# Scores before the output-weight product in the second attention, other waits for four roundings, and another form of the Newton step, in an eight-core chain of five blocks

## What was changed

On TensorE the second attention's scores go ahead of the product of tokens and `mo`, with one group of zeros between; two folds move from ahead of the turned probabilities to between their halves and to between the two output products. On ScalarE the rounding of the first four heads' matrices (`high_scores(0)`) moves to ahead of the copy of the turned tokens, and that of the other four to ahead of the q copy; the copy of U2 moves to VectorE, behind the row minima. On VectorE the rests of the first four heads (`rest_scores(0)`) come ahead of its q copy. The Newton step y0 * (1.5 + t1 * y0 * y0) becomes y0 * (1.5 + y0 * (y0 * t1)), whose last factor y0 is multiplied in with the normalising itself (two scalar operands); for the group normalisation gamma goes into the centring instead of into the scale. The declarations of `root`, `gy` and `rstd` are left out of the diff.

```diff
...
@@ -602,25 +602,28 @@
             for c in range(NCH):
                 pe.wait_ge((x2_act, x2_dve)[c], 1)
                 pe.matmul(PS[:, Q2_BANK[c], 0:P], a8[:, :], x2[:, P * c:P * c + P], start=True, stop=True).then_inc(q2_ready, 1)
+            keep_clock(1, U2_BANK)
+            for c in range(NCH):
+                pe.wait_ge((q2_act, q2_dve)[c], 1)
+                pe.matmul(PS[:, S2_BANK[c], 0:T], q2[:, P * c:P * c + P], x2[:, :], start=True, stop=True).then_inc(s2_ready, 1)
             pe.wait_ge(mo_ready, 1)
             for k in range(NCH):
                 i = pe.matmul(PS[:, U2_BANK, (C + 1) * k:(C + 1) * k + C + 1], x2[:, P * k:P * k + P], mo[:, L2HEAD, :], start=True, stop=True)
             i.then_inc(u2_ready, 1)
-            for c in range(NCH):
-                pe.wait_ge((q2_act, q2_dve)[c], 1)
-                pe.matmul(PS[:, S2_BANK[c], 0:T], q2[:, P * c:P * c + P], x2[:, :], start=True, stop=True).then_inc(s2_ready, 1)
 
             pe.wait_ge(tok_copied, 2)
             pe.wait_ge(alo_done, 1)
-            fold_out(1)
-            fold_out(2)
-            for c in range(NCH):
+            for c in range(NCH):
+                if c == 1:
+                    fold_out(1)
                 pe.wait_ge(exp2_done, c + 1)
                 for k in range(NCH):
                     i = pe.transpose(PS[:, PT2_BANK[c], P * k:P * k + P], p2[:, c, P * k:P * k + P], ident)
                 i.then_inc(pt2_ready, 1)
             pe.wait_ge(u2_done, 1)
             for c in range(NCH):
+                if c == 1:
+                    fold_out(2)
                 pe.wait_ge(pt2_copied[c], 1)
                 for k in range(NCH):
                     i = pe.matmul(PS[:, OUT2_BANK[c], 0:C + 1], pt2[:, k, P * c:P * c + P], out2_w[:, k, :], start=(k == 0), stop=(k == NCH - 1))
@@ -858,7 +861,7 @@
             act.wait_ge(gmv_done, 1)
             inverse_root(GN, gmv[:, 1:2], eps_gn, gy0_done)
             act.wait_ge(nmean_done, 1)
-            act.activation(xc[:, :], x1[:, :], ACT.Identity, bias=nmean[:, :]).then_inc(xc_done, 1)
+            act.activation(xc[:, :], x1[:, :], ACT.Identity, scale=bcol(B_GNG), bias=nmean[:, :]).then_inc(xc_done, 1)
             act.wait_ge(xc_done, 1)
             act.wait_ge(gsc_done, 1)
             act.activation(xn[:, :], xc[:, :], ACT.Identity, scale=gsc[:, :], bias=bcol(B_GNB)).then_inc(xn_done, 1)
@@ -910,14 +913,12 @@
                 act.activation(a_hi[:, 4 * n:4 * n + 4, :].rearrange("p h c -> p (h c)"), PS[:, A_BANK[n], :], ACT.Identity,
                                scale=-float(C) ** -0.5).then_inc(ahi_done, 1)
 
+            high_scores(0)
             act.wait_ge(xt_ready, 1)
             act.copy(x2[:, 0:P], PS[:, XT_BANK[0], 0:P]).then_inc(x2_act, 1)
-            high_scores(0)
+            high_scores(1)
             act.wait_ge(q2_ready, 1)
             act.copy(q2[:, 0:P], PS[:, Q2_BANK[0], 0:P]).then_inc(q2_act, 1)
-            act.wait_ge(u2_ready, 1)
-            act.copy(out2_w[:, :, :].rearrange("p k f -> p (k f)"), PS[:, U2_BANK, 0:NCH * (C + 1)]).then_inc(u2_done, 1)
-            high_scores(1)
             for c in range(NCH):
                 act.wait_ge(min2_done, c + 1)
                 act.activation(p2[:, c, :], PS[:, S2_BANK[c], 0:T], ACT.Exp, scale=-1.0, bias=mn2[:, c:c + 1]).then_inc(exp2_done, 1)
@@ -1062,14 +1063,13 @@
             dve.bn_aggr(gmv[:, :], PS[:, GN_BANK, 0:G4 * NSTAT]).then_inc(gmv_done, 1)
             dve.wait_ge(gmv_done, 1)
             st.link(dve.tensor_scalar(t1[:, GN, 0:1], gmv[:, 1:2], GN_EPS, -0.5, ALU.add, ALU.mult))
-            dve.tensor_scalar(nmean[:, :], gmv[:, 0:1], -1.0, None, ALU.mult).then_inc(nmean_done, 1)
+            dve.tensor_scalar(nmean[:, :], gmv[:, 0:1], -1.0, bcol(B_GNG), ALU.mult, ALU.mult).then_inc(nmean_done, 1)
 
 
             y = y0[:, GN, 0:1]
             dve.wait_ge(gy0_done, 1)
-            dve.tensor_scalar(gy[:, :], y, bcol(B_GNG), None, ALU.mult)
             st.link(dve.tensor_scalar(t2[:, GN, 0:1], y, y, t1[:, GN, 0:1], ALU.mult, ALU.mult))
-            dve.tensor_scalar(gsc[:, :], t2[:, GN, 0:1], 1.5, gy[:, :], ALU.add, ALU.mult).then_inc(gsc_done, 1)
+            dve.tensor_scalar(gsc[:, :], t2[:, GN, 0:1], 1.5, y, ALU.add, ALU.mult).then_inc(gsc_done, 1)
 
 
             for hi, lo, bias, hi_done, lo_done, side in ((q1_hi, q1_lo, B_BQ1, qhi_done, qlo_done, 0),
@@ -1139,25 +1139,24 @@
                 dve.tensor_scalar(t1[:, k, :], mv[:, k, :, 1], LN_EPS, -0.5, ALU.add, ALU.mult).then_inc(root_done, 1)
                 for c in range(NCH):
                     dve.tensor_scalar(centred[:, c, :], src(c), mv[:, k, c, 0:1], None, ALU.subtract).then_inc(root_done, 1)
-                steps = (1 + 3 * NCH) * (k - 1) + 1 + NCH
+                steps = (2 + 2 * NCH) * (k - 1)
                 dve.wait_ge(y0_done[k - 1], 1)
-                dve.wait_ge(root_done, steps - NCH)
-                for c in range(NCH):
-                    y = y0[:, k, c:c + 1]
-                    dve.scalar_tensor_tensor(t2[:, k, c:c + 1], y, y, t1[:, k, c:c + 1], ALU.mult, ALU.mult).then_inc(root_done, 1)
-                for c in range(NCH):
-                    dve.wait_ge(root_done, steps + c + 1)
-                    dve.scalar_tensor_tensor(rstd[:, k, c:c + 1], t2[:, k, c:c + 1], 1.5, y0[:, k, c:c + 1], ALU.add,
-                                             ALU.mult).then_inc(root_done, 1)
-
-            def wait_deviation(k, c):
-                dve.wait_ge(root_done, (1 + 3 * NCH) * (k - 1) + 1 + 2 * NCH + c + 1)
+                dve.wait_ge(root_done, steps + 1)
+                dve.tensor_tensor(t2[:, k, :], y0[:, k, 0:NCH], t1[:, k, :], ALU.mult).then_inc(root_done, 1)
+                dve.wait_ge(root_done, steps + 2 + NCH)
+                for c in range(NCH):
+                    dve.tensor_scalar(root[:, k, c:c + 1], t2[:, k, c:c + 1], y0[:, k, c:c + 1], 1.5, ALU.mult,
+                                      ALU.add).then_inc(root_done, 1)
+
+            def by_deviation(k, c, dst, src):
+
+                dve.wait_ge(root_done, (2 + 2 * NCH) * (k - 1) + 2 + NCH + c + 1)
+                return dve.tensor_scalar(dst, src, root[:, k, c:c + 1], y0[:, k, c:c + 1], ALU.mult, ALU.mult)
 
             def normalise(k, dst, f0):
 
                 for c in range(NCH):
-                    wait_deviation(k, c)
-                    dve.tensor_scalar(dst[:, c, f0:C], centred[:, c, f0:C], rstd[:, k, c:c + 1], None, ALU.mult).then_inc(norm_done[k - 1], 1)
+                    by_deviation(k, c, dst[:, c, f0:C], centred[:, c, f0:C]).then_inc(norm_done[k - 1], 1)
 
             def tokens(c):
                 return tok[:, c, :]
@@ -1178,8 +1177,6 @@
             normalise(LN2, xs[:, 0, :, :], 1)
             dve.wait_ge(xt_ready, 2)
             dve.tensor_copy(x2[:, P:T], PS[:, XT_BANK[1], 0:P]).then_inc(x2_dve, 1)
-            dve.wait_ge(q2_ready, 2)
-            dve.tensor_copy(q2[:, P:T], PS[:, Q2_BANK[1], 0:P]).then_inc(q2_dve, 1)
 
             def rest_scores(n):
                 dve.wait_ge(ahi_done, n + 1)
@@ -1188,10 +1185,14 @@
                                          ALU.mult, ALU.subtract).then_inc(alo_done, 1)
 
             rest_scores(0)
+            dve.wait_ge(q2_ready, 2)
+            dve.tensor_copy(q2[:, P:T], PS[:, Q2_BANK[1], 0:P]).then_inc(q2_dve, 1)
 
             for c in range(NCH):
                 dve.wait_ge(s2_ready, c + 1)
                 dve.tensor_reduce(mn2[:, c:c + 1], PS[:, S2_BANK[c], 0:T], AX.X, ALU.min).then_inc(min2_done, 1)
+            dve.wait_ge(u2_ready, 1)
+            dve.tensor_copy(out2_w[:, :, :].rearrange("p k f -> p (k f)"), PS[:, U2_BANK, 0:NCH * (C + 1)]).then_inc(u2_done, 1)
             rest_scores(1)
             dve.wait_ge(pt2_ready, 2)
             dve.tensor_copy(pt2[:, :, P:T], PS[:, PT2_BANK[1], 0:T].rearrange("p (k t) -> p k t", k=NCH)).then_inc(pt2_copied[1], 1)
@@ -1333,8 +1334,7 @@
             inverse_deviation(LNF, turned)
 
             for c in range(NCH):
-                wait_deviation(LNF, c)
-                dve.tensor_scalar(psum_s[:, c, :], in_s[:, S_PSUM2:S_PSUM2 + P // 2], rstd[:, LNF, c:c + 1], None, ALU.mult).then_inc(psum_done, 1)
+                by_deviation(LNF, c, psum_s[:, c, :], in_s[:, S_PSUM2:S_PSUM2 + P // 2]).then_inc(psum_done, 1)
             normalise(LNF, xf, 0)
             for c in range(NCH):
                 dve.wait_ge(xsum_ready, c + 1)
```

More of the change, by code:

```diff
@@ L125, in build @@
         lnv, y0 = sb("lnv", [P, 5, NCH]), sb("y0", [P, 5, NCH])
-        t1, t2, rstd = sb("t1", [P, 5, NCH]), sb("t2", [P, 5, NCH]), sb("rstd", [P, 5, NCH])
+        t1, t2, root = sb("t1", [P, 5, NCH]), sb("t2", [P, 5, NCH]), sb("root", [P, 5, NCH])
         gst, gmv = sb("gst", [P, G4, NSTAT]), sb("gmv", [P, 2])
-        gy, gsc = sb("gy", [P, 1]), sb("gsc", [P, 1])
+        gsc = sb("gsc", [P, 1])
         nmean = sb("nmean", [P, 1])
```

## What the kernel has to compute

```python
def _ln_t(v, eps=1e-05):
    m = jnp.mean(v, axis=-1, keepdims=True)
    s = jnp.var(v, axis=-1, keepdims=True)
    return (v - m) / jnp.sqrt(s + eps)

def _L2_attn_ref(x, Wq, bq, Wk, bk, Wv, bv):
    q = jnp.einsum('bnd,ed->bne', x, Wq) + bq
    k = jnp.einsum('bnd,ed->bne', x, Wk) + bk
    v = jnp.einsum('bnd,ed->bne', x, Wv) + bv
    att = jax.nn.softmax(jnp.einsum('bne,bme->bnm', q, k), axis=-1)
    return jnp.einsum('bnm,bme->bne', att, v)

x = _L0_conv_ref(x, ...)        # linear attention
x = _L1_conv_ref(x, ...)        # group norm, 8-head attention, head size 16
    # xn = (xg - mean) * rsqrt(var + 1e-5) * gn_gamma + gn_beta
t = _to_tokens(x)
t = t + _L2_attn_ref(_ln_t(t), ...)
t = t + _L2_ffn_ref(_ln_t(t), ...)    # 8 experts, top 2
t = t + _L3_attn_ref(_ln_t(t), ...)   # 8 heads of size 128
t = t + _L3_ffn_ref(_ln_t(t), ...)    # wavelet part and feed-forward
```

## Baseline

| | |
|---|---|
| time, median of 3 runs | 92.43 us (92.11 to 92.46) |
| the profiled execution's own time | 92.54 us |
| its span on the slowest core | 90.7 us (cores 89.9 to 90.7) |
| PE busy | 82.8 us, 91% |
| DVE busy | 59.3 us, 65% |
| ACT busy | 49.5 us, 55% |
| POOL busy | 29.0 us, 32% |
| granted TensorE clock | 1.000 on every core |
| chain that ended last | PE 67%, DVE 13%, ACT 7%, issue 4%, DMA 4% |

### Its profile

One profiled execution on the slowest core, in us unless ns is written; L12 is line 12 of the kernel. 1 busy time (PEld: TensorE's weight loads), 2 busy tenths in 40 slices (PEclk: granted clock), 3 DMA queues, 4 the chain that ended last, 5 costly groups with the idle time before them and its releaser, 6 DMA issues.

```text
span 90.7 us, 1868 instructions; the slowest of 8 cores (89.9 to 90.7 us)
## 1 busy us (share of the span) xinstructions
PE 82.8 (91%) x655; PEld 73.2 (81%) x655; DVE 59.3 (65%) x200; ACT 49.5 (55%) x132; POOL 29.0 (32%) x60
## 2 busy tenths in 40 slices
PE   5899987899999899999999999999999999998680
PEld 5796785797765887788999998789998999986670
DVE  4354361689736578695772568956799698895820
ACT  4121154527661537343987669416989697943650
POOL 6060069999995039200000000000524444400000
PEclk9999999999999999999999999999999999999999
DMA  3799999996000000000000000000000000000001
GB/s 20 253 230 270 322 300 327 325 306 239 15 0 11 0 4 4 0 0 0 0 7 0 0 0 0 0 0 7 0 0 0 4 0 0 0 0 7 0 0 58
DMA packets 2059, 6.15 MB, mean 68 GB/s; under 512 B 241, under 2 KB 1026, under 8 KB 1794
## 3 DMA queue, kind: packets, MB, share of 16 engines
q1 hardware_dynamic: 2048, 6.03, 22.1%
q10 hardware_dynamic: 2, 0.00, 0.0%
HBM read 5.90 MB, written 0.13 MB: 66 GB/s over the span
## 4 chain that ended last, share of the span: by engine, by line
PE 67%; DVE 13%; ACT 7%; issue 4%; DMA 4%; POOL 1%; ACTq 0%; DVEq 0%
PE PS L664 7%; PE PS L395 4%; DMA in_a<-dram_a 4%; PE PS L447 3%; PE PS L483 3%; PE PS L496 3%; ACT p L969 2%; PE PS L740 2%; PE PS L648 2%; PE PS L461 2%; PE PS L653 2%; PE PS L649 2%; PE PS L580 2%; PE PS L438 2%; PE PS L774 2%
## 5 line engine op out<-in xcount | busy, mean ns | idle before, releaser
L386 POOL TENSOR_SCALAR p<-p,rr 128x256 f32<-128x256 f32 x14 | 6.5, 480 | 34.6 <-DVE rr L1290 34.5
L395 PE MATMUL PS<-zeros 128*128 128x128 f32 x86 | 14.1, 314 | 1.1 <-POOL zeros L336 1.1
L395 PEld LDWEIGHTS PS<-zeros 128*128 128x128 f32 x86 | 12.9, 226 | 2.2 <-POOL zeros L336 1.1
L664 PE MATMUL PS<-w,hT 128*128 128x128 f32 x64 | 8.4, 278 | 0.0
L664 PEld LDWEIGHTS PS<-w,hT 128*128 128x128 f32 x64 | 7.7, 192 | 0.5 <-issue 0.5
L969 ACT ACTIVATE p<-PS,mn 128x256 f32<-128x256 f32 x16 | 7.5, 481 | 0.6 <-DVE mn L1276 0.6
L1251 DVE SCALAR_TENSOR_TENSOR tok<-PS,comb,tok 128x128 f32<-128x128 f32 x16 | 4.9, 346 | 4.1 <-PE PS L664 4.0
L940 ACT ACTIVATE hT<-PS,in_b 128x256 f32<-128x256 f32 x16 | 6.6, 470 | 1.8 <-PE PS L664 1.7
L377 POOL TENSOR_TENSOR w_hi<-w,zeros 128x256 fp32r<-128x256 f32 x8 | 5.9, 742 | 4.7 <-DVE xs L1160 4.7
L358 POOL TENSOR_TENSOR wfold<-wraw 128x1143 f32<-128x1143 f32 x3 | 6.3, 2085 | 0.0
L378 POOL TENSOR_TENSOR w_lo<-w,w_hi 128x256 fp32r<-128x256 f32 x8 | 5.9, 735 | 0.6
(11 more groups left out here) (258 smaller groups left out, 217.6 us busy)
## 6 DMA issues: line engine op xcount, KB each, us to landing
w<-dram_w SPq DMA_DIRECT2D x2, 1024.0 KB, 14.9
wraw<-dram_wv SPq DMA_DIRECT2D x1, 576.0 KB, 6.4
woT<-dram_wo SPq DMA_DIRECT2D x1, 576.0 KB, 8.3
wraw<-dram_wq SPq DMA_DIRECT2D x1, 576.0 KB, 9.7
wraw<-dram_wk SPq DMA_DIRECT2D x1, 576.0 KB, 10.9
wf1raw<-dram_wf SPq DMA_DIRECT2D x1, 256.0 KB, 15.6
wf<-dram_wf SPq DMA_DIRECT2D x1, 256.0 KB, 15.7
in_b<-dram_b SPq DMA_DIRECT2D x1, 251.5 KB, 3.7
```

The lines of the kernel that those rows point to most:

```text
L386: i = pool.tensor_scalar(p3[:, h % 2, c, :], p3[:, h % 2, c, :], rr3[:, h, c:c + 1], 0.0, ALU.mult, ALU.add)
L395: pe.matmul(PS[:, bank, 0:P], zeros[:, 0:P], zeros[:, 0:P], start=True, stop=True)
L664: i = pe.matmul(PS[:, bank, at:at + C], hT[:, e % 2, hc, P * c:P * c + P], w2[:, e, hc, :], start=(hc == 0), stop=(hc == HC - 1))
```

## Expected

The prediction took a serial chain hopping between TensorE, ScalarE and VectorE as the bound, at full clock. It summed 92.43 - 0.13 (group normalisation) - 0.0 (second attention) - 0.1 (layer normalisations) = 92.2 us, range 91.6 to 92.75.

## Timing with the edit

The kernel now needs 0.52% more time.

The changed kernel is slower: 92.81 us (median of 20 runs, 92.36 to 93.76) against 92.39 us for the kernel before (20 runs, 91.94 to 92.60) in the same job. The ratio is 1.0052, with a 95% interval of 1.0038 to 1.0066, so 0.5% or 0.4 to 0.5 us. The forecast of 92.2 us has the wrong sign, and 92.81 us lies above its range. Some executions run in a slower state, so every ratio here, and every median given beside one, is of the fast executions alone.

What follows compares the result with a forecast made beforehand.

Steps and rivals of the forecast that it cites:

- The layer normalisations: Four layer normalisations: a 0.13 us instruction saved, less direct dependence and operands; 0.03 us gain each, 0.1 us in all.
- The fold between the output products: Second attention: two more passes, about 0.25 us, between output products; end between 0.1 us earlier and 0.1 later, counted zero.
- The scores earlier: Second attention: scores no longer queue behind the 0.61 us output-weight product and could start about 0.1 us earlier.
- The group normalisation: Group normalisation: one VectorE instruction (gy) leaves the chain, which loses 0.13 us, counted in full.
- The slower side: Second output product 0.1 us late, each layer normalisation 0.1 us more, group normalisation gaining nothing: 92.9 us; chance 0.13.

## Review

### Why the prediction was wrong

**The main cause.** The largest cost is the second per-partition scalar operand in the normalising of the four layer normalisations, about 0.3 us. It makes each such instruction 62 to 64 ns longer (344 ns against 280 at 128 elements, 310 against 248 at 64). TensorE needs both chunks, one behind the other on VectorE, so the pair ends 0.11 us later. With nothing changed but that operand replaced by a constant, the way from the first copy of the first attention's weighted values to the last addition fell from 63.58 to 63.24 us (median of the eight cores), and the kernel took 92.47 us, ratio to the kernel before 1.0013 (0.9989 to 1.0037); with the old small steps put back as well the way was 63.27 us. The second cost is the fold between the output products, 0.15 to 0.2 us. Together with the rest of the order (+0.05) and the gain of the group normalisation (-0.2) that makes 0.3 us in the traces. The medians of the runs are 0.42 us apart; most of the remainder goes with the ten of 20 runs in which two neighbouring cores had a granted clock of 0.988 to 0.993. Without them the changed kernel took 92.62 us against 92.39, a value inside the forecast's range but still slower and not faster. The cause of that clock is open.

**The layer normalisations: the step that failed.** The forecast set one saved small instruction of 0.13 us against direct dependence and operands at 0.05 us each, and took a net gain of 0.03 us for each normalisation; it doesn't say how the sum goes. Measured, each pair of normalising instructions ended 0.11 us later. The saved instruction was worth 0.07 us and not 0.13, since the next small step now waits for it (0.19 us from start to start, against 0.27 for the two it replaces). The next step then took an operand that it didn't have before (208 ns against 155), which used up most of that, so the normalising started only 0.01 to 0.02 us sooner. Behind it the new operand is paid twice, 2 x 0.06 us, because two normalising instructions follow each other. The price of an operand was nearly right (0.06 us against 0.05); what was mis-sized is the gain (0.01 to 0.02 us where 0.13 us stood against its costs) and the number of operands on the path. The four together cost 0.03, 0.11, 0.10 and 0.07 us at the next milestone behind each (against the same kernel with the old layer normalisations), not -0.1 us. The profile of before already held the price of an operand: 213 ns for a small instruction with one and 155 ns for one without.

Four VectorE instructions fewer in the layer normalisations, and VectorE busy 0.8 us longer, is the short form of it. The slope tells what kind of cost it is: from 64 to 128 elements the instruction grows by 32 ns with one operand and by 34 ns with two, that is 0.5 ns per element in both. The Trainium skill, page "VectorE: DVE Perf Modes", section "The perf-mode tier table", has fp32 tensor_scalar from SBUF at twice the base rate, 1227 ns for 2048 elements. That is 0.6 ns per element with the fixed time in it (an estimate from that figure), and the measured slope fits it. The second operand leaves the slope as it is; it adds a fixed time, which weighs most on short instructions.

**The fold between the output products: the step that failed.** The forecast knew the fold's place and counted zero, since "the second product could start only some 0.45 us behind the first anyway". Those 0.45 us were the first product's own passes on TensorE, not a wait with room in it: before, the eight passes ran as one group of 1.13 us. The second product started 0.74 us behind the first (37.07 and 37.81), and the interval from the first reciprocal to the addition of the second chunk grew from 0.66 to 0.87 us, by 0.21 us for a fold of two passes. With this fold alone put behind the products it was 0.66 us again and the way to the last addition 0.15 us shorter; in the kernel with the old layer normalisations the same move gave 0.2 us.

**The scores earlier: right in direction, half in size, and not passed on.** The first row minimum was expected 0.1 us earlier; with the order alone it came 0.05 us earlier. By the second copy of the turned probabilities this was gone. A second fold, which the forecast left out, now stands between the two halves of the turned probabilities. TensorE turned the second half from 0.05 us behind the end of the exponentials before, and from 0.18 us behind it after (medians of the eight cores). The copy starts 0.04 us behind the end of the turning in both kernels, so it is TensorE that it waits for; VectorE, with the copy of the output-weight product (0.43 us) now in front, is free 0.06 us ahead of it and would be the next limit. This is read from the traces; no run moved that fold alone. As it stands, with the fold between the output products put back behind them, the new order is worth nothing measurable (+0.05 us by the trace).

**The group normalisation: right.** 0.13 us were forecast and 0.12 us measured at xn, in every core. With this part alone the kernel took 92.23 us against 92.35 (ratio 0.998, 0.9949 to 1.001), and the last addition came 0.22 us sooner by the trace, of which 0.12 us are explained. In the first attention of the changed kernel part of it is missing: four of the eight cores, all of one die, reach the first copy of the weighted values 0.17 to 0.2 us later than the others, and end as much later. In the kernel before two cores show the same step and in other variants none to four. What sets it is open; the kernel before has it too, so it doesn't need the change.

**The slower side.** The forecast named a slower outcome, 92.9 us, from a late second product, dependent steps and second operands, and gave it a chance of 0.13. Its sizes were 0.1 us for the fold (measured 0.15 to 0.2), 0.1 us for each layer normalisation (measured 0.3 for the four, all of it the operand and none of it the dependent steps) and no gain of the group normalisation (measured 0.12 to 0.2). That the 92.9 us come so near to 92.81 is in part luck: with the measured parts the sum is 92.39 - 0.21 + 0.05 + 0.19 + 0.27 = 92.7 us, near the 92.62 us of the runs without the lowered clock.

### What to carry to other kernels

Moving a factor out of a one-element instruction into the wide ones behind it is no saving when each wide one pays a fixed price for the extra operand and there are more of them in a row on the path: count up to the end of the last consumer, not to the start of the first. Between two matmul groups that follow each other without a gap there is no room for filler, however long the distance between their starts looks. When changes are bundled, a ladder that undoes one part at a time shows which to keep: here the kernel without the second operand and with the fold behind took 92.16 us against 92.35, ratio 0.9963 (0.9938 to 0.9987) to the kernel before. When medians over cores are compared, look at each core first: a step that some cores show by chance moves the median like a real change.

### What the runs showed of the hardware that was not expected

A per-partition scalar operand has a fixed price on both engines. On VectorE an instruction of one or two elements in the normalisations takes 154 to 156 ns with none (138 to 168 ns elsewhere), 208 to 214 ns with one and 263 to 274 ns with two. On ScalarE the centring of 128x256 elements with a per-partition bias took 492 ns, and 587 ns once gamma came in as a per-partition scale:

```profile
L861 ACT ACTIVATE xc<-x,nmean 128x256 f32<-128x256 f32 x1 | 0.5, 492 | 0.0
```

```profile
L864 ACT ACTIVATE xc<-x,nmean,in_b 128x256 f32<-128x256 f32 x1 | 0.6, 587 | 0.0
```

(groups by form, ScalarE, before and after). The Trainium skill, page "ScalarE: Activation LUTs", section "What ACT_TABLE_LOAD costs", gives about 93 ns for each such operand of an ACTIVATE; the 95 ns here agree. It cost nothing, since in the kernel after xc still ended at 13.61 us, ahead of gsc at 13.67 us, but a margin of 0.06 us is all that is left there.

Half of the runs of the changed kernel show two neighbouring cores with a mean granted clock of 0.988 to 0.993 and took 93.06 us in the median against 92.62 for the rest, while none of the 62 executions behind the medians of the variants does. No run here shows why.
